# Experts' gated products turned two tiles late and multiplied three tiles late, in three buffers

**Profiler page.** One profiled execution on the slowest core, in us unless ns is written; L12 is line 12 of the kernel. 1 busy time (PEld: TensorE's weight loads), 2 busy tenths in 40 slices (PEclk: granted clock), 3 DMA queues, 4 the chain that ended last, 5 costly groups with the idle time before them and its releaser, 6 DMA issues. The chain is left out here.

```text
span 1403.0 us, 27233 instructions
## 1 busy us (share of the span) xinstructions
PE 1187.1 (85%) x8528; PEld 816.9 (58%) x8528; DVE 773.5 (55%) x2032; ACT 519.5 (37%) x1049; POOL 434.9 (31%) x559
## 2 busy tenths in 40 slices
PE   8789999676595259999999346999979999999998
PEld 4367777544353147777878323777754555545554
DVE  5167777756472236666756494788864343343431
ACT  7455555222230024443433146555542222122221
POOL 5311121174777425555555353222110000000000
PEclk9899999797888579999999779899998999999999
DMA  8299000153225355445544390000000000000000
GB/s 175 53 325 359 1 1 1 45 101 74 94 93 212 131 178 158 142 146 169 160 131 138 124 372 13 1 1 1 1 2 0 16 16 0 16 15 15 16 9 22
DMA packets 100740, 123.77 MB, mean 88 GB/s; under 512 B 33984, under 2 KB 76051, under 8 KB 100631
## 3 DMA queue, kind: packets, MB, share of 16 engines
q1 hardware_dynamic: 86807, 87.98, 21.1%
q0 software_dynamic: 13824, 34.38, 6.9%
HBM read 61.78 MB, written 64.72 MB: 90 GB/s over the span
## 5 line engine op out<-in xcount | busy, mean ns | idle before, releaser
L1743 PE MATMUL psA<-H,B 128*128 128x512 f16 x1024 | 223.5, 379 | 0.0
L1668 DVE SCALAR_TENSOR_TENSOR H<-psA,H 128x512 f16<-128x512 f32 x128 | 88.3, 690 | 209.2 <-ACT H L1711 209.2
L1424 POOL DMA_INDIRECT y_rows<-YB,pair x160 | 155.5, 972 | 155.4 <-DVE YB L1479 82.2
L1711 ACT ACTIVATE H<-psA 128x512 f16<-128x512 f32 x128 | 76.4, 597 | 253.3 <-PE psA L1743 253.3
L1743 PEld LDWEIGHTS psA<-H,B 128*128 128x128 f16 x1024 | 100.1, 98 | 119.3
L1534 PE MATMUL psH<-W,XT 128*128 x640 | 168.9, 387 | 0.4 <-ACT XT L1436 0.4
L1085 POOL DMA_INDIRECT x_rows<-XN,slot_s x128 | 131.0, 1024 | 73.5 <-issue 51.4
L876 ACT ACTIVATE PHT<-psT 128x512 f16<-128x512 f32 (+1 forms) x192 | 93.7, 521 | 120.0 <-PE psT L936 119.9
L812 DVE TENSOR_REDUCE mx<-psS 128x8 fp32r<-128x616 f32 x128 | 101.6, 795 | 52.9 <-PE psS L915 50.9
L819 DVE TENSOR_TENSOR PLT<-psT,PHT 128x512 f16<-128x512 f32 (+1 forms) x192 | 109.5, 597 | 25.9 <-ACT PHT L876 25.9
L1436 ACT ACTIVATE XT<-psX 128x256 f32<-128x256 f32 x160 | 61.3, 383 | 156.9 <-PE psX L1517 123.6
(11 more groups left out here) (218 smaller groups left out, 2108.5 us busy)
## 6 DMA issues: line engine op xcount, KB each, us to landing
XG<-x_rows SPq DMA_DIRECT2D x160, 134.0 KB
y_rows<-zero_row SPq DMA_DIRECT2D x4, 4096.0 KB
G<-y_rows SPq DMA_DIRECT2D x7, 2048.0 KB, 10.2
x_rows<-zero_row SPq DMA_DIRECT2D x33, 134.0 KB, 7.4
X<-in_x SPq DMA_DIRECT2D x8, 512.0 KB, 8.0
QT<-in_w SPq DMA_DIRECT2D x1, 4096.0 KB
out_x<-OUT SPq DMA_DIRECT2D x8, 512.0 KB, 2.9
y_rows<-YB,pair POOLq DMA_INDIRECT x160
```

What stands on the lines that cost most here:

```text
L1424: pool.indirect_dma_start(y_rows[:, :], bass.IndirectOffsetOnAxis(ap=pair[u // HALF][:, u % HALF:u % HALF + 1], axis=0), YB[u][:], None, b ...
L1668: dve.scalar_tensor_tensor(out=H[layer][1][:, o], in0=psA[k % 4][:], scalar=0.0, in1=H[layer][0][:, o], op0=ALU.max, op1=ALU.subtract).the ...
L1743: last = pe.matmul(psA[k % 4][:], W[:, c, o * P:(o + 1) * P], src[part][:, c], start=n == 0, stop=n == 2 * n_in - 1)
```

**Old kernel.**

| | before |
|---|---|
| median of 3 runs (lowest, highest) | 1398.29 us (1388.64, 1401.55) |
| the profiled execution's own time | 1404.75 us |
| its span | 1403.0 us |
| busy: PE, DVE, ACT, POOL | 85%, 55%, 37%, 31% |
| experts' up products (line 1534), first to last start | 505.1 to 782.9 us |
| experts' down products (line 1548), first to last start | 510.2 to 785.1 us |
| up product, down product, turn of HB (median of one) | 379 ns, 382 ns, 273 ns |
| HT copy, HB product, YB scale on VectorE (mean or median of one) | 291 ns, 278 ns, 482 ns |
| indirect store of YB on POOL (mean of one) | 972 ns |
| PE busy, and granted clock, in 600 to 640 us | 39.58 of 40 us, 1.00 |

**Reference program.**

```python
def swiglu(x, w1, w2, w3):
    return jax.nn.silu(x @ w1) * (x @ w3) @ w2
...
for e in range(E):
    pos = jnp.nonzero(pair_expert == e, size=C, fill_value=P)[0]
    valid = pos < P
    safe = jnp.minimum(pos, P - 1)
    tok = jnp.where(valid, pair_token[safe], 0)
    w = jnp.where(valid, pair_weight[safe], 0.0)
    xg = xf[tok]
    out = swiglu(xg, W1[e], W2[e], W3[e]) * w[:, None]
    y = y.at[tok].add(out)
```

**Change tried.** HB has three buffers instead of two. In TensorE's step j the turn is that of product j-2 and the down product that of tile j-3. On VectorE the copy to HT is that of tile j-2 and the scaling into YB that of tile j-3; the product into HB stays that of tile j. The steps behind the loops are longer by one tile. The waits are moved along; `y_store` now works out its buffer and its round from j.

```diff
@@ -1378,7 +1378,7 @@
         pair = [space(st, "pair", [P, HALF], I32) for _ in range(2)]
         XT = [space(st, "XT", [P, KC, P]) for _ in range(2)]
         SG = [space(st, "SG", [P, HID]) for _ in range(2)]
-        HB = [space(st, "HB", [P, HID]) for _ in range(2)]
+        HB = [space(st, "HB", [P, HID]) for _ in range(3)]
         HT = [space(st, "HT", [P, P]) for _ in range(2)]
         YB = [space(st, "YB", [P, D]) for _ in range(AHEAD)]
         psX = [banks(st, "psX", [P, KC, P]) for _ in range(2)]
@@ -1472,38 +1472,42 @@
                     own.done(dve.tensor_scalar(pair[h][:], to_gate[h][:, :, 0], NOWHERE, None, ALU.add))
                     dve.sem_inc(met, 1)
 
-                def y_store(j, u, g):
+                def y_store(j):
+                    u, g = j % AHEAD, j // AHEAD
                     dve.wait_ge(y_done, j + 1)
-                    if g is not None:
+                    if g:
                         dve.wait_ge(stored[u], g * 16)
                     dve.tensor_scalar(YB[u][:], psY[u % 2][:], to_gate[u // HALF][:, u % HALF, 1:2], None,
                                       ALU.mult).then_inc(y_out, 1)
 
+                def hidden_out(j):
+                    dve.wait_ge(h_turned, j + 1)
+                    if not below(j, 2):
+                        dve.wait_ge(y_done, j - 1)
+                    dve.tensor_copy(HT[j % 2][:], psT[j % 2][:]).then_inc(ht_out, 1)
+
                 def body(j, u, g):
                     if u % HALF == 2:
                         meta(j - 2, u // HALF, g)
-                    if not below(j, 1):
-                        v = (u + 1) % 2
-                        dve.wait_ge(h_turned, j)
-                        if not below(j, 3):
-                            dve.wait_ge(y_done, j - 2)
-                        dve.tensor_copy(HT[v][:], psT[v][:]).then_inc(ht_out, 1)
+                    if not below(j, 2):
+                        hidden_out(j - 2)
                     dve.wait_ge(silu_s, j + 1)
-                    if not below(j, 2):
-                        dve.wait_ge(h_turned, j - 1)
-                    dve.tensor_tensor(HB[u % 2][:], SG[u % 2][:], psH[u % 2][:, HID:], ALU.mult).then_inc(h_out, 1)
-                    if not below(j, 2):
-                        y_store(j - 2, (u - 2) % AHEAD, None if below(j, AHEAD + 2) else (g if u >= 2 else g - 1))
+                    if not below(j, 3):
+                        dve.wait_ge(h_turned, j - 2)
+                    dve.tensor_tensor(HB[j % 3][:], SG[u % 2][:], psH[u % 2][:, HID:], ALU.mult).then_inc(h_out, 1)
+                    if not below(j, 3):
+                        y_store(j - 3)
                     if j == CONVERT_AT[0] - 2:
                         binary.lines(dve)
                     if j in SUBTRACT_AT:
                         binary.difference(dve, SUBTRACT_AT.index(j))
                 for j in range(ETILES):
                     body(j, j % AHEAD, j // AHEAD)
-                dve.wait_ge(h_turned, ETILES)
-                dve.tensor_copy(HT[1][:], psT[1][:]).then_inc(ht_out, 1)
+                hidden_out(ETILES - 2)
+                y_store(ETILES - 3)
+                hidden_out(ETILES - 1)
                 for k in (2, 1):
-                    y_store(ETILES - k, AHEAD - k, ETILES // AHEAD - 1)
+                    y_store(ETILES - k)
 
             @block.tensor
             def _(pe):
@@ -1539,7 +1543,7 @@
                     pe.wait_ge(h_out, j + 1)
                     if not below(j, 2):
                         pe.wait_ge(ht_out, j - 1)
-                    pe.transpose(psT[v][:], HB[v][:], ident[:]).then_inc(h_turned, 1)
+                    pe.transpose(psT[v][:], HB[j % 3][:], ident[:]).then_inc(h_turned, 1)
 
                 def down(j, v, e):
                     pe.wait_ge(ht_out, j + 1)
@@ -1554,14 +1558,16 @@
                     up(j, u % 2, expert(j))
                     if j % EXPERT_LOADS == LOAD_AT and j + EXPERT_LOADS < ETILES:
                         load_experts(j - LOAD_AT + EXPERT_LOADS)
-                    if not below(j, 1):
-                        turn_h(j - 1, (u + 1) % 2)
                     if not below(j, 2):
-                        down(j - 2, u % 2, expert(j - 2))
+                        turn_h(j - 2, u % 2)
+                    if not below(j, 3):
+                        down(j - 3, (u + 1) % 2, expert(j - 3))
                     if not from_end(j, ETILES, 2):
                         turn_x(j + 2, (u + 2) % AHEAD, g + 1 if u >= AHEAD - 2 else g)
                 for j in range(ETILES):
                     body(j, j % AHEAD, j // AHEAD)
+                turn_h(ETILES - 2, 0)
+                down(ETILES - 3, 1, expert(ETILES - 3))
                 turn_h(ETILES - 1, 1)
                 down(ETILES - 2, 0, expert(ETILES - 2))
                 down(ETILES - 1, 1, expert(ETILES - 1))
```

**Estimate beforehand.** The prediction took TensorE to bound the experts' stage, so all savings lie on the path: -7.5 us of waits plus 1.5 us kept make -6 us. It forecast 1392 us, range 1384 to 1402 us.

**After the run.** Change in run time: +1.1%.

The changed kernel took 1415.75 us (median of 10 runs, 1400.81 to 1421.18), the kernel before 1400.09 us in its 10 runs: a ratio of 1.0112, with a 95% interval of 1.0067 to 1.0157. It is slower, by about 16 us. Ratios are taken from the fast executions of both kernels (one over 1.5% above the fastest of its kernel is left out), so a ratio can differ a little from that of the medians.

A forecast was written before the change was run, and what follows sets the result against it.

The forecast's parts named there:

- TensorE bounds the stage at 1.63 us for a tile: Experts' stage: turned products follow each other after 1.63 us without gaps; 160 tiles are 261 us of the stage's 280 us.
- The waits for the gated product HB: TensorE's weight load before the turn, from 520 us on: waited 8.9 us for HB, 11 times; its matmuls 4.4 us.
- The rival of the prediction: Write of `pair` waiting for later stores: half a microsecond beyond slack in 38 groups gives 1417 us; over 1% slower: 0.04.
- 8.9 us of waits are about 7.5 us lost: TensorE's waits for HB, priced by one event's proportion: 1.27 us lost where the weight load idled 1.51 us.
- nearly all of them end before TensorE comes: Waits for HB: with the turn one tile (1.63 us) later, nearly all are over when TensorE reaches it.
- 1.5 us kept: Cost remaining in the stage from the longest wait, 2.3 us, and stalls where VectorE's copy to HT is late too.
- the event that the prediction measured: First product to turn, 559.25 to 561.39 us: 2.14 us against 0.87 undisturbed, 1.27 us lost; weight load idle 1.51.
- stalls in which the copy to HT is late too: VectorE's copy keeps its distance to the down product, so these still cost something, within the 1.5 us kept.
- the 19 us that it called fill, drain and waits: Experts' stage: some 19 us of its 280 us, beyond the 261 us of 160 tiles at 1.63 us.

**Why the prediction was wrong.**

The forecast was 1392 us, 1384 to 1402; measured were 1415.75 us, a ratio of 1.0112 (1.0067 to 1.0157).

**The main cause.** While GpSimd issues the indirect stores of the experts' outputs, TensorE's completion signals are at times held for about 1 to 2 us and then arrive in one burst. The change makes these holds more frequent and longer, and TensorE then stops at the down product. Over 0.3 us late were 47 of 427 recorded signals before and 193 of 466 after, and over 1.2 us late 10 and 111; 33 of the 40 groups of four tiles had a step that was held up in the same place, and the steps of over 1.9 us lost 34.5 us instead of 16.7. With the stores left out no signal was late in either order, the stage took 259.6 us (changed) and 261.2 us (before) instead of 292.7 and 277.2, and the kernels took 0.981 and 0.978 of the time of before. Those two times are not told apart. A second pair of traces, with one short memset behind each store that left the times as they were, shows the same direction with less difference: 106 of 438 and about 55 of 415 signals late, and stages of 281.7 and 277.9 us.

**What was right.** TensorE bounds the stage at 1.63 us for a tile. The waits for the gated product HB went away entirely: no such wait is left in the changed kernel, where there were 8.9 us. The rival of the prediction, a growing wait of the index write for the stores, was not the cause: the profile names that wait once, for 0.8 us, and three more of 2.6 us in all have no releaser. That this rival's 1417 us lies next to the measured 1415.75 us is chance.

**The step that failed** is the one that priced those waits: "8.9 us of waits are about 7.5 us lost", and with the turn one tile later "nearly all of them end before TensorE comes", with 1.5 us kept. It took the waits for HB as lateness of ScalarE and VectorE that one more tile of slack would cover. They were mostly begun by held signals of TensorE itself. In the event that the prediction measured, at 560 us of the kernel before, the updates of an up product, a turn, a down product and a turn of rows came 2.04, 1.97, 1.58 and 1.40 us after the ends by the model, and ScalarE and VectorE started 0.04 us apart:

```profile
560.73 0.28 ACT L1445 ACTIVATE SG<-psH 128x128 f32<-128x128 f32 x1 [1.83 <-PE psH L1534]
560.77 0.29 DVE L1490 COPY HT<-psT 128x128 f32<-128x128 f32 x1 [1.95 <-remote]
...
561.38 0.14 PEld L1542 LDWEIGHTS psT<-ident,HB 128*128 128x128 f32 x1 [1.51 <-DVE HB L1494]
```

This wait and the longest one, of 2.3 us behind signals up to 3.4 us late, make up 3.8 of the 8.9 us. Of the other nine waits, 0.4 to 0.7 us each, seven stand in a step in which the signal of a turn of rows came 0.81 to 0.95 us late. VectorE does its index work in such a step too:

```profile
594.93 0.38 ACT L1436 ACTIVATE XT<-psX 128x256 f32<-128x256 f32 x1 [1.23 <-PE psX L1517]
...
596.33 0.29 DVE L1490 COPY HT<-psT 128x128 f32<-128x128 f32 x1 [0.21 <-DVE pair L1472]
596.53 0.28 DVE L1494 TENSOR_TENSOR HB<-SG,psH 128x128 f32<-128x128 f32 x1
...
596.86 0.14 PEld L1542 LDWEIGHTS psT<-ident,HB 128*128 128x128 f32 x1 [0.68 <-DVE HB L1494]
```

So VectorE's work is part of the short waits, but with the stores left out and this work kept, the waits for HB fell to 0.9 us. A hold stops every edge that starts at TensorE. The change widened one edge, HB to the turn, and left the next one as it was: the copy to HT still has one step before the down product. So TensorE passed the turn and stopped a tenth of a microsecond later at the down product, for 20.7 us in all in place of the 4.4 us at the turn. The prediction named stalls in which the copy to HT is late too, and put them, with the longest wait, at 1.5 us; that term is where the cost came in. It also had no term for the holds getting more and longer with the change: the steps of over 1.9 us lost 16.7 us before and 34.5 us after. And the 19 us that it called fill, drain and waits were for the most part holds too: with the stores left out, the old order's stage fell from 280.4 to 264.4 us, counted to the end of the last down product.

**Which half of the change.** With the product turned one tile late as before, and only the down product and the store moved to three tiles late, the ratio was 0.9996 (0.9965 to 1.0026), and 9 of 433 signals were over 1.2 us late. So the late output alone isn't the cause, and the slowdown needs the later turn. Whether the later turn would still cost time if the copy to HT had a third buffer and one more step, as it had in that run, was not tried. With VectorE's index work moved one step later in the changed kernel the ratio stayed at 1.009 (1.0053 to 1.0127).

**Why the late turn brings more holds** is argued and not shown. In the traces the changed kernel's TensorE has already turned the product when a hold ends, and waits only for HT; VectorE then mostly delivers two outputs about 0.8 us apart, GpSimd issues three stores 1.28 us apart, and the next hold begins. In the kernel before the turn is still to be done, and in its two long holds the second output came about 1.2 us after the first. Stores less than 1.3 us apart number 27 before and 69 after. But close stores also follow from a hold, so the count doesn't tell which comes first. With stores kept 1.92 us apart no recorded signal was late in either order (0 of 409, 0 of 448), but GpSimd then bounded the stage and the kernels took 1.020 and 1.011 of the time of before. With the closest stores 1.38 us apart the changed kernel had 64 of 409 signals late, 16 of them over 1.2 us, and a ratio of 1.0068 (1.0018 to 1.0119), which overlaps the 1.0112 of the change. So the distance of the stores, or a GpSimd that is never idle, does away with the holds; which of the two isn't settled. What inside the chip holds the signals was not found.

**What to carry to other kernels.**

Before slack is added to one edge, look at what made it late. If two engines that wait for different signals of the same producer start within some hundredths of a microsecond of each other, the producer's signals were late, and slack on one edge only moves the stop to the next one: here from a wait for HB to a wait for HT, in a kernel that came out 16 us slower. A share of "remote" or "issue" before a small copy, with the producer's matmul long ended by the model, is the sign to look for; the times of the semaphore updates tell whether it is so.

Leaving the side traffic out in both orders is the run that tells such a cause from the order itself.

**What the runs showed of the hardware.**

- Completion signals of TensorE can lag the matmuls by 2 us, in single events by 3.4 us, while the matmuls go on, and drain at 0.03 to 0.06 us each: six within 0.21 us. It happened beside indirect stores from GpSimd (193 of 466 recorded updates over 0.3 us late), never in the same stage without them (0 of 585 and 0 of 587), nor with the stores 1.92 us apart (0 of 409 and 0 of 448). SyncE was stopped at the same time: a register instruction of it with a median of 0.04 us took 0.58 us and ended at 593.65 us, 0.07 us before the burst.
- The store's span on GpSimd is 0.97 us, but its landing comes later: of the store issued at 590.54 us the first updates from the DMA came at 592.78 us. The Trainium skill, Perfetto Trace Analysis, section "DMA Instruction — SWDGE (GPSIMD)", says that this span ends with the making of descriptors and not with the transfer; the trace agrees.
- Without stores all updates were recorded; with them 123 to 180 of some 590 TensorE updates of a stage are missing from the record.
- A memset of 128x64 on GpSimd, 0.17 us, behind each store moved the next store by 0.02 us; a second one that had to wait for the first moved it by 0.6 us. GpSimd takes 0.77 us from the end of the output that it waits for to the start of its store; that this time no longer overlapped the store before fits the 0.6 us and is not shown.
